# A graph network's layer 0: the low one-hot with its 128 matmul weights contiguous

## What was changed

The low one-hot is stored with the order (quad, panel, value) instead of (quad, value, panel): the 128 weights of a matmul are adjacent in memory, where they were 4 elements (8 bytes) apart. The compare that writes it keeps its 2048 results per partition; it now writes along the values, with the iota read at a step of 4 elements and the digit repeated 128 times in the innermost dimension. The moving one-hots stay as they were.

```diff
+        lo_rows = [o[0].rearrange("p q w c -> p (q w c)").rearrange("p (q c w) -> p q c w", q=HQ, c=QUAD) for o in oh]
...
             def one_hot_lo(h):
-                V.tensor_tensor(oh[h][0], numbers(P), repeated(digs[h][:, LO], P), ALU.is_equal)
+                V.tensor_tensor(lo_rows[h], iota4[:, :, 0].unsqueeze(1).unsqueeze(1).to_broadcast([P, HQ, QUAD, P]),
+                                digs[h][:, LO].rearrange("p (q c) -> p q c", q=HQ).unsqueeze(3).to_broadcast([P, HQ, QUAD, P]),
+                                ALU.is_equal)
...
-                lo, code, wtd = oh[h]
+                lo, code, wtd = lo_rows[h], oh[h][1], oh[h][2]
...
-                       lo[:, g, :, k], code[:, g, :, k].rearrange("p (b d) -> p b d", b=NT), start=True, stop=True, skip_group_check=True)
+                       lo[:, g, k, :], code[:, g, :, k].rearrange("p (b d) -> p b d", b=NT), start=True, stop=True, skip_group_check=True)
...
-                                 lo[:, g, :, k], wtd[:, j, g, :, k].rearrange("p (b d) -> p b d", b=NT), start=(j == 0), stop=(j == 2), skip_group_check=True)
+                                 lo[:, g, k, :], wtd[:, j, g, :, k].rearrange("p (b d) -> p b d", b=NT), start=(j == 0), stop=(j == 2), skip_group_check=True)
```

## What the kernel has to compute

```python
# layer 0
h = x @ W
deg = segment_sum(ones, col); dinv = rsqrt(deg)
msg = h[row] * (dinv[row] * dinv[col])[:, None]
x = layernorm(x + relu(segment_sum(msg, col) + b))
# layers 1 and 3 use segment_sum(x[src] * edge_weight[:, None], dst)
```

## Where the time went without the edit

| | us |
|---|---|
| time, median of 3 runs (2113.93 to 2126.78) | 2123.56 |
| the profiled execution | 2130.72 |
| span of its trace | 2128.9 |
| TensorE matmuls busy | 1889.9 |
| VectorE busy | 1282.8 |
| GpSimd busy | 732.5 |
| ScalarE busy | 447.1 |

### Its profile

The page is one execution under the profiler, slowest core; times in us unless marked ns, Lnnn a source line. Parts: engine busy times, 40 slices in busy tenths (PEclk is TensorE's granted clock), DMA queues, the critical chain, the costliest instruction groups (busy, mean ns, idle before and its releaser), DMA issues.

```text
span 2128.9 us, 38284 instructions
## 1 busy us (share of the span) xinstructions
PE 1889.9 (89%) x13533; PEld 1653.3 (78%) x13533; DVE 1282.8 (60%) x2915; ACT 447.1 (21%) x1000; POOL 732.5 (34%) x567
## 2 busy tenths in 40 slices
PE   6679999999999999999389788898777887899998
PEld 5468888888888788888278777787776784588887
DVE  9577677777777421212388878888877876411111
ACT  0421222122212100100223222332223224300000
POOL 0112222222222200001488888888888850000000
PEclk9989999999999999999655555555655555699999
DMA  6111111111121434443233333333333322044441
GB/s 175 49 57 73 66 65 80 80 66 65 65 96 66 186 114 155 143 159 106 53 84 86 81 81 86 85 86 83 81 78 79 84 57 93 32 167 167 167 167 42
DMA packets 110199, 202.38 MB, mean 95 GB/s; under 512 B 70372, under 2 KB 87061, under 8 KB 100483
## 3 DMA queue, kind: packets, MB, share of 16 engines
q1 hardware_dynamic: 54851, 141.62, 18.8%
q0 software_dynamic: 55232, 59.15, 11.5%
HBM read 152.00 MB, written 53.36 MB: 96 GB/s over the span
## 4 chain that ended last, share of the span: by engine, by line
PE 72%; POOL 8%; issue 7%; DVE 5%; DMA 4%; ACT 3%; DVEq 0%; SPq 0%; another core or an unknown queue 0%; POOLq 0%; ACTq 0%
PE bank L1219 25%; PE bank L1155 10%; PE bank L1163 10%; PE bank L1285 10%; POOL ring L445 8%; PE bank L1152 4%; DMA ring<-attention_rows,work 2%; PE bank L1276 2%; PE bank L1181 2%; PE bank L1349 2%; DMA work<-in_src 1%; PE bank L1259 1%; PE bank L1227 1%; PE bank L1172 1%; PE bank L1332 1%
## 5 line engine op out<-in xcount | busy, mean ns | idle before, releaser
L445 POOL DMA_INDIRECT ring<-attention_rows,work x425 | 572.7, 1348 | 154.9 <-issue 144.6
L1285 PE MATMUL bank<-work,ring 125*65 125x48 f32 x3400 | 395.9, 303 | 0.0
L1285 PEld LDWEIGHTS bank<-work,ring 125*65 125x65 f32 x3400 | 388.4, 225 | 8.3
L1155 PE MATMUL bank<-work 128*128 128x100 bf16 x2400 | 304.1, 273 | 0.0
L1219 PE MATMUL bank<-big,ring 128*128 128x256 f32 x1250 | 273.0, 379 | 1.4 <-DVE x_sb L816 1.4
L1219 PE MATMUL bank<-big 128*128 128x256 f32 x1250 | 272.9, 379 | 0.0
L1219 PEld LDWEIGHTS bank<-big,ring 128*128 128x128 f32 x1250 | 236.5, 190 | 33.8 <-DVE x_sb L816 2.2
L1219 PEld LDWEIGHTS bank<-big 128*128 128x128 f32 x1250 | 236.6, 190 | 31.7
L1155 PEld LDWEIGHTS bank<-work 128*128 128x128 bf16 x2400 | 242.6, 117 | 0.0
L1163 PE MATMUL bank<-big 128*128 128x256 bf16 x1875 | 213.9, 276 | 14.6 <-ACT big L488 14.6
L1152 PE MATMUL bank<-work 128*128 128x100 bf16 x800 | 218.3, 273 | 7.0 <-DVE work L778 4.6
(11 more groups left out here) (204 smaller groups left out, 2180.8 us busy)
## 6 DMA issues: line engine op xcount, KB each, us to landing
adjacency<-big SPq DMA_DIRECT2D x25, 1600.0 KB, 5.2
ring<-adjacency SPq DMA_DIRECT2D x25, 1600.0 KB, 7.0
big<-adjacency SPq DMA_DIRECT2D x25, 1600.0 KB, 6.9
ring<-attention_rows,work POOLq DMA_INDIRECT x425
edge_rows<-edge_list SPq DMA_DIRECT2D x1, 4983.0 KB
x_sb<-in_x SPq DMA_DIRECT2D x1, 3072.0 KB
out_x<-xnT SPq DMA_DIRECT2D x24, 128.0 KB, 4.3
attention_rows<-ring SPq DMA_DIRECT2D x13, 135.0 KB, 2.2
```

The source lines that it names most:

```text
L445: G.indirect_dma_start(out=rows[0:EP, s, c, 0:ZG], out_offset=None, in_=ztab[:, :], in_offset=bass.IndirectOffsetOnAxis(ap=idx[:, s, c:c + ...
L1155: ins = mm(w_banks[b][:, 0:NT * QUAD * PAN].rearrange("p (b d) -> p b d", b=NT)[:, :, cols], lo[:, g, :, k], wtd[:, j, g, :, k].rearrange( ...
L1285: ins = mm(sum_banks[three(s)][0:FH, h * WIN:(h + 1) * WIN], rows[0:EP, s, c, h * FH:(h + 1) * FH], prob[:, s % 2, c, h * WIN:(h + 1) * WI ...
```

## Forecast, written ahead of the run

Layer 0 was taken as bound by TensorE, and after the change by a loop through all engines: 22.0 us per tile for 23.6, 25 x 1.6 = 40 us less, giving 2084 us, range 2048 to 2122.

## Timing with the edit

The edit cost 1.1% of the run time.

The changed kernel takes 2145.44 us (median of 4 runs, 2139.28 to 2154.0) beside 2125.1 us before (median of 4). The ratio of the means is 1.011, 95% interval 1.0056 to 1.0164, which is 12 to 35 us slower. The forecast was 2084 us.

A forecast was written before the change was run, and what follows sets the result against it.

The forecast's parts named there:

- The failed step: One-hot matmuls of layer 0: strided weight load costs some 50 ns of 95; 58 ns after, 4.7 us less TensorE work per tile.
- the compare loses its speed: VectorE's low one-hot compare: one element per cycle, 2.2 us instead of 1.22, 2 us more per tile.
- The strongest way to the other side: One-hot matmuls: strided moving one-hots set 95 ns, TensorE gains nothing, compare adds 0.7 us per tile, 2141 us; slower by over 1%: 0.11.
- The rest of the sum: Layer 0 tile: loop of 21 us on average plus 0.7 us for the compare, taken as 22.0 us for 23.6.
- the loop through additions, store, memset, gather and field transposes: Loop through all engines, from one tile's field transposes to the next: 21 us on average, slower compare adds about 0.7 us.
- the 21.3 us that VectorE was said to need per tile: VectorE's work per tile in layer 0 with the slower compare: about 21.3 us, 2 us of it added.

## Review

### Why the prediction was wrong

**The failed step: where the 95 ns of a one-hot matmul come from.** The prediction compared a one-hot matmul (100 moving columns, 95 ns) with one of the aggregate (256 columns, 111 ns), saw that the first had strided weights, and took 50 ns for a strided weight load that stands in the open. So it expected 58 ns with adjacent weights, 4.7 us less TensorE work per tile. The matmuls kept a pitch (distance between starts) of 92 ns. The two kinds of matmul differ in three things, not one: the layout of the weights, the layout of the moving data, and the pattern written to PSUM. Varied alone on the kernel before, adjacent weights gave 92 ns and 2119 us, adjacent moving data gave 44 ns and 2041 us, both 44 ns and 2040 us, and an adjacent write (with adjacent weights) 92 ns and 2114 us. The moving operand's step of 8 bytes is the cost, 0.92 ns per column for 0.44. The weight load is all but hidden in either layout: 1.5 ns of a pitch of 92, nothing at 44. The Trainium skill, TensorE: Matmul & The Clock Gate, section Weight-path perf modes, says that the fast weight load is on for 128 weights that are not fp32, and that it reads them "packed or strided". By this rule adjacent weights had nothing to switch on, and the traces agree: 44 ns with weights 8 bytes apart and with adjacent ones.

**Right: the compare loses its speed.** It was expected to go from 1.22 to 2.2 us, and takes 2.28. The Trainium skill, VectorE: DVE Perf Modes, section Mode 2×_1P, asks for 16-bit data with a step of one element. The trace agrees: 0.60 ns per element while four neighbours stood together in both inputs, and 1.11 ns with one input at a step of four elements and the other repeated.

**The main cause of the measured time is this compare.** With the weights read adjacent but the old compare kept, the kernel took 2119 us and was level with the kernel before (ratio 0.9998); with the new one 2145 us (1.011). In the changed kernel's trace it acts in the middle of the tile. The sixth addition is queued behind it on VectorE and frees its PSUM bank late, and TensorE stands ahead of the eighth and last quad (a quad is 16 one-hot matmuls): its weight loads 12.5 us over 19 tiles of 150 to 600 us, 0.66 us each, its matmuls 0.6 us in the tile looked at. The granted clock doesn't explain the time: an aggregate at a lower clock, 10.0 us for 8.36, stands in 3 of 25 tiles before, in 4 of the changed kernel and in 7 with adjacent weights and the old compare. An ordinary tile takes 23.6 us before, 23.4 with adjacent weights and the old compare, and 24.0 with both changes: the compare costs 0.6 us of it, and the matmuls, 1.5 ns faster each, give about 0.25 back. The mean grew from 23.34 to 23.88 us, 13.6 us over 25; 2 us of that are in the first tile, where TensorE waits for VectorE twice, each time 1.1 us longer. With the sixth addition put ahead of the compare the kernel was not faster either: 2157 us, 24.6 us a tile. VectorE then waited 0.90 us for the quad, and its string of work up to the normalisation, which TensorE needs for the next tile, became the limit. So the compare cost time in both places that were tried.

**The strongest way to the other side was what happened.** The prediction named it: the pitch comes from the strided moving data, nothing is gained, the compare delays every tile by 0.7 us, 2141 us. The mechanism is the one measured. That the time, 2145 us, lies so near is in part luck: layer 0 grew by 13.6 us, where 25 x 0.7 would be 17.5, and some 10 us came from later layers. An outcome slower by over 1% was given a chance of 0.11, too little for a step on which the whole gain hung and that the trace had left among three explanations.

**The rest of the sum came near by luck.** With the pitch really down, by adjacent moving data under the new compare, a tile took 21.4 us and the kernel 2079 us, where the prediction had 22.0 and 2084. But the prediction took 21 us for the loop through additions, store, memset, gather and field transposes and 0.7 us for the compare in it. With the old compare and the pitch down, a tile took 20.0 us, about 1 us less, and TensorE waited about 1 us in each for GpSimd's fields (the edge data of a coming tile, which it transposes). With the new compare that wait was nearly gone (3.5 us over 21 tiles) and TensorE waited for VectorE's additions, 2.3 us a tile. Of the 1.35 us that a tile grew by, 0.9 was a slower aggregate (75 matmuls of 256 columns), 9.2 us for 8.36, at a granted clock of 0.94 for 1.00 over 200 to 600 us. The loop was put too long and the way to the end was another. Nor does a row bear out the 21.3 us that VectorE was said to need per tile: in the changed kernel it is busy 354.5 of 450 us, 18.9 us of a tile.

What stays open: about 10 us of the difference between the two profiled spans lie in later layers, whose code is the same. Two other kernels with the slower compare don't show them: 1431.3 and 1430.2 us behind the last transposes, for 1442.5 in the changed kernel and 1432.6 in the one before. I put them down to spread between executions, which was not tested. Why the clock fell in some tiles and not in others is open too.

### What to carry to other kernels

When a matmul is slower than its columns explain, list every way in which it differs from the fast one (weights, moving data, PSUM pattern) before giving the cost to one; reading other elements of the same tile is a cheap way to vary each alone. Lay the moving operand out first: it is read for every matmul column, while the weight load here was all but hidden. And a new layout is paid for by whoever writes it: look at the innermost dimension of the writer's inputs, and at what is queued behind the writer on its engine.

### What the runs showed of the hardware

- A bf16 moving operand at a step of 4 elements (8 bytes) ran at 0.92 ns per column, an adjacent one at 0.44 (100 columns, granted clock 0.99 to 1.00 over 200 to 600 us).
- The layout of 128 bf16 weights changed the pitch by 1.5 ns behind strided moving data (93.5 to 92) and not at all behind adjacent data (44 ns in both), though the load's own busy time fell in the trace, 115 to 97 ns. That busy time is no measure of what a load costs here: it is longer than the pitch.
- Writing 100 results to PSUM in runs of four with a step of 16 columns cost nothing beside writing them adjacent, at a pitch of 92 ns; the same runs of four still allowed a pitch of 44 ns behind adjacent moving data.
- The same aggregate of 75 matmuls took 8.36 us at a granted clock of 1.00 and 9.99 us at 0.83. The number of slow ones differed between profiles of nearly equal kernels (3, 4, 7 and 2 of 25), so the mean of 25 tiles moved by up to 0.3 us with them, while the commonest tile length did not.
